# A two-layer graph network: single-row transfers for a few tiles, sums laid out by relation, loads moved

## The diff under test

In laps 5, 10, 15 and 20 of each layer the last tile of slot 0 is fetched by SyncE, with 128 transfers of one row each, 26 issued per block, their row numbers read into registers 16 at a time. `sums` is ordered by relation, then node. The turning of the source numbers is a transpose and no longer a matmul with the identity. Layer 2's bias is added once to `x_sb` by VectorE and no longer by TensorE per block. The clearing of `sums` by a DMA becomes a memset of VectorE. The edge arrays are loaded by SyncE, the parameters behind the stores of the first rows. The loops over laps are unrolled on GpSimd, ScalarE, VectorE and SyncE. The start is ordered otherwise.

```diff
+ROWWISE_LAPS = (5, 10, 15, 20)
+ROWWISE_PER_LAP = 26
+        sums_of = sums[:, :].rearrange("p (r n) -> p r n", r=R)
+        rowwise_rows = sb("rowwise_rows", [P, 2, F])
...
         # SyncE
-            sp.wait_ge(sums_by_pool, 1)
-            sp.dma_start(sums[:, CLEAR_BY_ACT:], sums[:, 0:NODES * R - CLEAR_BY_ACT]).then_inc(sums_by_dma, 16)
+            sp.dma_start(dst_sb[:, :], dst).then_inc(edges_loaded, 16)
+            sp.dma_start(type_sb[:, :], edge_type).then_inc(edges_loaded, 16)
+            sp.dma_start(base_sb[:, :], window_base).then_inc(edges_loaded, 16)
...
+            def gather_rowwise(l, first, count):
+                values = []
+                for row in range(first, min(first + count, P * len(ROWWISE_LAPS))):
+                    i, p = row // P, row % P
+                    if p == 0:
+                        buffer = rowwise_buffer(l, i)
+                        if i >= 2:
+                            sp.wait_ge(windows_summed[l], ROWWISE_LAPS[i - 2] * SLOTS + 1)
+                        elif l == 1:
+                            sp.wait_ge(windows_summed[0], ROWWISE_LAPS[i - 2 + len(ROWWISE_LAPS)] * SLOTS + 1)
+                    if not values:
+                        run = min(INDEX_RUN - p % INDEX_RUN, first + count - row)
+                        _, loaded = nc.values_load_multi_w_load_instructions(
+                            rowwise_index[i:i + 1, p:p + run], engines=[mybir.EngineType.SP], ...)
+                        values = list(loaded)
+                    sp.dma_start(rowwise_rows[p:p + 1, rowwise_buffer(l, i), :], rows[l][ds(values.pop(0), 1), :]
+                                 ).then_inc(rowwise_gathered[l][i], 16)
...
+                if fin is regular_finish[l]:
+                    gather_rowwise(l, 0, 2 * ROWWISE_PER_LAP)
+                    for b in range(LAST):
+                        gather_rowwise(l, (b + 2) * ROWWISE_PER_LAP, ROWWISE_PER_LAP)
+                        store_block(l, fin, b)
...
         # GpSimd
-                for k in range(GROUP - by_matmul(l, lap, s)):
+                for k in range(GROUP - by_matmul(l, lap, s) - rowwise(l, lap, s)):
                     gather_tile(l, s, k, rows_gathered[l][s])
...
-                with pool.Fori(MATMUL_FROM[l], LAPS) as lap:
+                for lap in range(MATMUL_FROM[l], LAPS):
...
         # VectorE
-                nc.vector.tensor_tensor(sums[:, ds(cols[j], COLS)], sums[:, ds(cols[j], COLS)],
-                                        window_ps[s % 2][:, j * COLS:(j + 1) * COLS],
-                                        ALU.add).then_inc(window_added[l], 1)
+                its_sums = sums_of[:, :, ds(cols[j], NODES_IN_WINDOW)]
+                nc.vector.tensor_tensor(its_sums, its_sums, window_ps[s % 2][:, j * COLS:(j + 1) * COLS]
+                                        .rearrange("p (r n) -> p r n", r=R), ALU.add).then_inc(window_added[l], 1)
...
+            nc.vector.memset(sums[:, CLEAR_BY_ACT:], 0.0).then_inc(sums_cleared, 1)
...
                     if l == 0 and is_static(lap) and lap == 1:
                         edge_regularity()
+                        dve.wait_ge(params_loaded, 96)
+                        own = x_sb[:, :].rearrange("p (b f) -> p b f", f=F)
+                        nc.vector.tensor_tensor(own, own, b_sb[1][:, None, :].to_broadcast([P, BLOCKS, F]), ALU.add
+                                                ).then_inc(x_biased, 1)
...
         # TensorE
+                    if k == GROUP - 1 and rowwise(l, turn, s):
+                        i = ROWWISE_LAPS.index(turn)
+                        pe.wait_ge(rowwise_gathered[l][i], 16 * P)
+                        of = rowwise_rows[:, rowwise_buffer(l, i), :]
...
-                    last = nc.tensor.matmul(sources_ps[:, k * P:(k + 1) * P],
-                                            source_cols[:, k:k + 1].to_broadcast([P, P]), identity[:, :],
-                                            start=True, stop=True)
+                    last = nc.tensor.transpose(sources_ps[:, k * P:(k + 1) * P],
+                                               source_cols[:, k:k + 1].to_broadcast([P, P]), identity[:, :])
...
-                nc.tensor.matmul(product[:, 0:F], ones[0:1, :], b_sb[l][:, :], start=True, stop=False)
+                if l == 0:
+                    nc.tensor.matmul(product[:, 0:F], ones[0:1, :], b_sb[l][0:1, :], start=True, stop=False)
...
-                block_sums = sums[:, b * BCOLS:(b + 1) * BCOLS].rearrange("p (n r) -> p r n", r=R)
                 for r in range(R):
-                    last = nc.tensor.matmul(product[:, 0:F], block_sums[:, r, :], W_sb[l][:, r * F:(r + 1) * F],
+                    last = nc.tensor.matmul(product[:, 0:F], sums_of[:, r, b * P:(b + 1) * P], W_sb[l][:, r * F:(r + 1) * F],
                                             start=False, stop=(r == R - 1))
```

More of the change, by code:

```diff
@@ L90, in gnn_kernel @@
         sums = sb("sums", [P, NODES * R])
+        sums_of = sums[:, :].rearrange("p (r n) -> p r n", r=R)
         W_sb = [sb(f"W_sb{l}", [P, R * F]) for l in range(2)]
         root_sb = [sb(f"root_sb{l}", [P, F]) for l in range(2)]
-        b_sb = [sb(f"b_sb{l}", [1, F]) for l in range(2)]
+        b_sb = [sb(f"b_sb{l}", [P, F]) for l in range(2)]
         src_sb = sb("src_sb", [P, TILES], i32)
@@ L171, in gnn_kernel @@
         select_by_dve = sem("select_by_dve")
+        rowwise_indexed = sem("rowwise_indexed")
+        rowwise_gathered = [[sem(f"rowwise_gathered{l}_{i}") for i in range(len(ROWWISE_LAPS))] for l in range(2)]
         std_set = sem("std_set")
-        sums_by_dma = sem("sums_by_dma")
-        sums_by_pool = sem("sums_by_pool")
         sums_cleared = sem("sums_cleared")
@@ L269, in raw_groups, with rowwise, rowwise_so_far, rowwise_buffer @@
             return RAW_GROUPS if l == 0 else 0
+        def rowwise(l, lap, s):
+            return s == 0 and lap in ROWWISE_LAPS
+        def rowwise_so_far(lap):
+            return sum(before <= lap for before in ROWWISE_LAPS)
+        def rowwise_buffer(l, i):
+            return (l * len(ROWWISE_LAPS) + i) % 2
         def raw_tile(t):
@@ L294, in _ @@
                              ).then_inc(rows_stored, 16)
+            for l, (w, root, b) in enumerate(((W1, root1, b1), (W2, root2, b2))):
+                sp.dma_start(W_sb[l][:, :], w).then_inc(params_loaded, 16)
+                sp.dma_start(root_sb[l][:, :], root).then_inc(params_loaded, 16)
+                sp.dma_start(b_sb[l][:, :], b.partition_broadcast(P)).then_inc(params_loaded, 16)
+            sp.dma_start(constants_sb[:, FIRST_CONSTANTS:], constants[:, FIRST_CONSTANTS:]).then_inc(last_constants_loaded, 16)
@@ new lines, in _ @@
+            sp.dma_start(rowwise_index[:, :], rowwise_src).then_inc(rowwise_indexed, 16)
+            def gather_rowwise(l, first, count):
[11 more added lines that the diff above has]
+                        _, loaded = nc.values_load_multi_w_load_instructions(
+                            rowwise_index[i:i + 1, p:p + run], engines=[mybir.EngineType.SP], min_val=0,
+                            max_val=N_NODES - 1,
+                            skip_runtime_bounds_check_because="a source node, an index of the gathers as well")
+                        values = list(loaded)
+                    sp.dma_start(rowwise_rows[p:p + 1, rowwise_buffer(l, i), :], rows[l][ds(values.pop(0), 1), :]
+                                 ).then_inc(rowwise_gathered[l][i], 16)
@@ new lines, in store_block @@
+            def store_block(l, fin, b):
+                made, goes = (h_rows[1], rows[1]) if l == 0 else (out_sb, out_rows)
+                sp.wait_ge(fin["staged"], b + 1)
+                sp.dma_start(goes[ds(b * P, P), :], made[:, ds(b * F, F)]).then_inc(fin["stored"], 16)
+                if fin is regular_finish[0]:
+                    sp.dma_start(sums_of[:, :, ds(b * P, P)], zeros[:, :].rearrange("p (r n) -> p r n", r=R)
+                                 ).then_inc(fin["sums_released"], 16)
@@ L296, in store @@
             def store(l, fin):
                 made, goes = (h_rows[1], rows[1]) if l == 0 else (out_sb, out_rows)
[L298 to L304, removed]
+                if fin is regular_finish[l]:
[3 more added lines that the diff above has]
+                        store_block(l, fin, b)
+                else:
+                    with sp.Fori(0, LAST) as b:
+                        store_block(l, fin, b)
@@ L307, in store @@
                 sp.wait_ge(fin["stored"], 16 * BLOCKS)
+            sp.wait_ge(rowwise_indexed, 16)
+            sp.wait_ge(rows_stored, 16 * CHUNKS)
             sp.wait_ge(zeros_ready, 1)
@@ L318, in _ @@
             nc.gpsimd.memset(ones[:, :], 1.0).then_inc(ones_ready, 1)
-            nc.gpsimd.memset(sums[:, 0:CLEAR_BY_POOL], 0.0).then_inc(sums_by_pool, 1)
+            nc.gpsimd.memset(sums[:, 0:CLEAR_BY_POOL], 0.0).then_inc(sums_cleared, 1)
             pool.wait_ge(src_loaded, 16)
@@ L385, in chunk_rows @@
```

(82 more changed lines are left out.)

36 lines of the change are left out of this document (13 added, 23 removed).

## What the kernel has to compute

```python
# x [3125, 128], 50,000 edges sorted by dst, 4 relations, all fp32
h  = relu(layernorm(x))
ew = (edge_weight - min) / (max - min + 1e-8)
def conv(h, W, root, bias):
    m = sum((edge_type == r)[:, None] * (h[src] @ W[r]) for r in range(4)) * ew[:, None]
    return segment_sum(m, dst, 3125) + h @ root + bias
out = x + conv(relu(conv(h, W1, root1, b1)), W2, root2, b2)
```

## Where the time went without the edit

| | |
|---|---|
| median of 3 runs | 852.15 us (852.0 to 854.39) |
| profiled execution: own time, span | 852.26 us, 850.3 us |
| granted TensorE clock, share of full speed | 0.991 |
| PE busy | 794.6 us (93%), 5945 matmuls |
| DVE, ACT busy | 662.5 us (78%), 594.9 us (70%) |
| POOL busy | 612.2 us (72%), 651 instructions |
| chain that ended last | PE 73%, DVE 12%, issue 5%, DVEq 3%, POOL 2%, ACT 2% |

### Its profile

How to read it: one execution, slowest core, us unless ns; L and a number is a source line. 1 busy time by engine, 2 the same in 40 slices (tenths; PEclk the granted TensorE clock), 3 DMA queues, 4 the chain that set the end, 5 groups by cost and what they waited for, 6 DMA issues and landing times.

```text
span 850.3 us, 21304 instructions
## 1 busy us (share of the span) xinstructions
PE 794.6 (93%) x5945; PEld 764.4 (90%) x5945; DVE 662.5 (78%) x998; ACT 594.9 (70%) x1923; POOL 612.2 (72%) x651
## 2 busy tenths in 40 slices
PE   0568999999999999999978999999999999999997
PEld 0468999999999999999978999999999999999997
DVE  7657788788778878887748887888788778878872
ACT  7776777777777777777667776776677677666762
POOL 7676777777777777777727777777777777777773
PEclk9999999999999999999989999999999999999999
DMA  8322222222222222222212222222222222222221
GB/s 309 105 53 62 76 69 69 81 69 69 67 82 69 68 82 70 68 67 84 69 52 54 54 60 56 57 59 56 56 57 59 56 57 59 56 57 56 59 57 37
DMA packets 36877, 59.68 MB, mean 70 GB/s; under 512 B 11812, under 2 KB 22288, under 8 KB 36688
## 3 DMA queue, kind: packets, MB, share of 16 engines
q0 software_dynamic: 20608, 42.25, 19.1%
q1 hardware_dynamic: 15632, 15.81, 5.4%
q10 hardware_dynamic: 576, 0.70, 0.3%
HBM read 45.95 MB, written 4.84 MB: 60 GB/s over the span
## 4 chain that ended last, share of the span: by engine, by line
PE 73%; DVE 12%; issue 5%; DVEq 3%; POOL 2%; ACT 2%; DMA 1%; ACTq 0%; POOLq 0%
PE gather_ps L892 24%; PE window_ps L857 15%; PE edge_ps L892 14%; DVE source_onehot L627 10%; PE block_ps L947 10%; PE other_block_ps L907 5%; PE block_ps L927 2%; PE block_ps L925 2%; POOL h_rows L324 2%; DVEq L598 1%; DVE sums L608 1%; DVEq L608 1%; ACT select L428 1%; DVE gathered L638 1%; ACT select L421 1%
## 5 line engine op out<-in xcount | busy, mean ns | idle before, releaser
L329 POOL DMA_INDIRECT gathered<-rows,slot_index x628 | 593.8, 945 | 220.2 <-issue 198.9
L627 DVE TENSOR_TENSOR source_onehot<-other_block_ps,constants_sb 128x1664 fp32r<-128x1664 f32 (+1 forms) x276 | 497.6, 1818 | 36.2 <-PE other_block_ps L907 30.4
L428 ACT ACTIVATE select<-select,weight,minus_weight 128x96 f32<-128x96 f32 x766 | 295.5, 456 | 38.6 <-ACT select L421 36.6
L892 PE MATMUL gather_ps<-parts,source_onehot 128*128 128x256 f32 x2300 | 309.7, 288 | 0.3 <-DVE source_onehot L627 0.3
L892 PEld LDWEIGHTS gather_ps<-parts,source_onehot 128*128 128x128 f32 x2300 | 284.8, 191 | 0.5 <-DVE source_onehot L627 0.5
L421 ACT ACTIVATE select<-constants_sb,key 128x96 f32<-128x96 f32 x766 | 225.0, 364 | 0.0
L857 PE MATMUL window_ps<-select,gathered 128*128 128x96 f32 x1532 | 199.9, 274 | 4.7 <-ACT select L428 2.7
L857 PEld LDWEIGHTS window_ps<-select,gathered 128*128 128x128 f32 x1532 | 189.9, 194 | 6.0 <-issue 4.8
L608 DVE TENSOR_TENSOR sums<-sums,window_ps 128x96 f32 x392 | 98.5, 251 | 102.9 <-PE window_ps L857 70.4
L892 PE MATMUL edge_ps<-parts,source_onehot 128*128 128x256 f32 x1150 | 162.2, 293 | 6.8 <-DVE parts L646 3.5
L892 PEld LDWEIGHTS edge_ps<-parts,source_onehot 128*128 128x128 f32 x1150 | 145.6, 194 | 15.6 <-DVE source_onehot L627 11.9
(11 more groups left out here) (85 smaller groups left out, 212.1 us busy)
## 6 DMA issues: line engine op xcount, KB each, us to landing
gathered<-rows,slot_index POOLq DMA_INDIRECT x628, 2.5
sums<-zeros SPq DMA_DIRECT2D x24, 256.0 KB, 2.9
x_sb<-x_blocks SPq DMA_DIRECT2D x5, 320.0 KB, 8.2
sums<-sums SPq DMA_DIRECT2D x1, 1600.0 KB, 12.5
rows<-h_rows SPq DMA_DIRECT2D x5, 320.0 KB, 6.4
rows<-h_rows SPq DMA_DIRECT2D x24, 64.0 KB
out_rows<-h_rows SPq DMA_DIRECT2D x24, 64.0 KB
W_sb<-W SPq DMA_DIRECT2D x2, 256.0 KB
```

The lines of the kernel that those rows point to most:

```text
L329: nc.gpsimd.indirect_dma_start(out=gathered[:, s, k, :], out_offset=None, in_=rows[l], in_offset=bass.IndirectOffsetOnAxis(ap=slot_index[: ...
L428: last = nc.scalar.activation(select[:, s, k, :], select[:, s, k, :], ACT.Relu, bias=weight[:, ds(g * GROUP + k, 1)], scale=minus_weight[: ...
L627: nc.vector.tensor_tensor(source_onehot[:, blocks, :], sources_ps[:, None, k * P:(k + 1) * P].to_broadcast([P, count, P]), node_id[:, bloc ...
L892: last = nc.tensor.matmul(gather_ps[q // len(HALVES)][:, 0:PARTS * F], source_onehot[:, b, :], parts[l][:, b, :, :].rearrange("p q f -> p ...
```

## Forecast, written ahead of the run

The prediction took GpSimd's row gathers to bound both layers. Gathers -10, unrolling -1, layer ends -6 and the start +3 summed to -14 us, so 838 us, with 829 to 850 us in 8 cases of 10.

## On the chip

The kernel now needs 2.5% less time.

| | before | after |
|---|---|---|
| median | 853.15 us (852.0 to 854.39, 4 runs) | 831.45 us (830.51 to 832.51, 4 runs) |
| ratio, 95% interval | | 0.9746 (0.9723 to 0.9768) |
| profiled execution: own time, span | 852.26, 850.3 us | 832.51, 830.6 us |
| PE busy | 794.6 us (93%) | 720.6 us (87%) |
| POOL busy | 612.2 us (72%) | 608.2 us (73%) |

The kernel is faster by 21.7 us, where 14 were forecast; 831.45 us lies in the range. Four groups of the page after; the first and the third answer to the earlier trace rows. The relation matmuls (now L1003) fell from 396 to 281 ns, the gathers (now L381) kept their length, TensorE's window sums (now L907) stand idle 54.1 us, most of it for gathered rows, and the turning shows 138 records in place of 276.

A forecast was written before the change was run, and what follows sets the result against it.

The forecast's parts named there:

- GpSimd's row gathers bound both layers: Both layers: gathers of 945 ns with 0.30 us of issue between them, a pitch of 1.25 us, were taken to set the time.
- 318 pitches that fill layer 2: Layer 2, first to last gather: 318 x 1.25 us already fills the 398.2 us, so GpSimd hardly ever stands still.
- Speeding TensorE alone gives little: TensorE, nearly as full: its last window sums begin about 3 us after the last gather, so its relief alone gains little.
- Unrolling GpSimd's loop: GpSimd's loop over laps: unrolling saves only about 1 us, because the pitches already fill the time between layer 2's gathers.
- Eight gathers at 1.25 us: GpSimd, both layers: four gathers fewer in each layer save 8 x 1.25 = 10 us.
- Behind each layer's last gather: Each layer's end: 1.2 us of TensorE's lag and 1.7 us of shorter relation matmuls saved, 2 x 2.9 = 6 us.
- The start: Start of layer 1: VectorE's bias addition and a memset ahead of window sums that an index hangs on cost +3 us.
- The pass that adds the bias: VectorE at the start: adding the bias over 3,200 columns, estimated at 3.5 us, within the start's +3 us.
- The feared way to slower: 1,024 single-row transfers disturb 620 gathers by 0.06 us each: 37 us more, kernel at 875 us; slower given 0.08.

## Review

### Why the prediction had the direction and the range, and missed what set the pace of layer 1

**Main cause.** In the kernel before, TensorE set the pace of layer 1: its laps took 16.57 us, with no idle time between matmuls, where GpSimd's 13 gathers needed 16.22 (one starts 1.2475 us after the other, a pitch). The change shortened TensorE's lap to 15.05 to 15.7 us where nothing else held it. Eight relation matmuls, which now read `sums` in one run instead of with a stride of four, went from 2.03 to 1.06 us, the turning of the sources from 0.91 to 0.51 us; layer 2 also lost its bias matmul. Some 0.24 us a lap come from something else in the change and stay open. That passed the pace to GpSimd, from which the change also took eight gathers.

With TensorE's work put back and all else kept, the kernel took 847.6 us, so 16.2 of the 21.7 us hang on that relief. In the traces 11.3 us of it lie in layer 1 and 2.7 us in layer 2. With the single-row transfers alone left out the kernel took 841.3 us, so they are worth 9.8 us beside the relief. With both put back it took 850.3 us, so without the relief they were worth 2.7 us at most (1.0 us by the ratios to the kernel before on each chip).

**The failed step: "GpSimd's row gathers bound both layers".** The forecast took this from 318 pitches that fill layer 2, and for layer 2 it was nearly right: the gathers alone need 396.7 of 398.17 us there. TensorE's laps of 16.63 us were the longer ones, but GpSimd, gaining 0.4 us a lap, met its wait only in the last three. With neither relief nor transfers in the changed kernel, layer 2 took 410.0 us from its first gather to the end; relief alone made it 409.5, transfers alone 406.0. Layer 1 was not looked at, and there the step fails: GpSimd waited 0.34 us more than the usual 0.30 before one gather in each of 19 laps. The trace calls that wait "issue"; the gather started 0.98 us after the start of the copy of its index, lap by lap, as it did where the trace names the index. "Speeding TensorE alone gives little" fails with it: without any transfers, the relief took the kernel from 850.3 to 841.3 us.

**Unrolling GpSimd's loop, forecast at 1 us.** Alone, in the kernel before, it gave nothing: 853.4 against 853.5 us. It was priced from the time in layer 2 that the pitches left over, and that was mostly three waits at the layer's end, 1.1 us. Layer 1 had 19 more, 6.5 us. All of them, 7.6 us, went with TensorE's relief and not with the loop. This is the term by which the sum fell short, 14 us against 21.7.

**Eight gathers at 1.25 us, forecast at 10 us.** Right in size, as the run without the transfers shows (9.8 us), but in layer 1 on a condition that the forecast didn't see: with TensorE's work as before, four transfers took 0.9 us off layer 1 and 4.0 us off layer 2.

**Behind each layer's last gather, forecast at 2.9 us, measured at 1.9 and 1.95 us.** The relation matmuls there took 1.97 us for 8 in place of 2.13, not 1.1. Freed, TensorE waited 2.7 us for rows in the last lap of layer 1, its granted clock fell from 1.00 to 0.62 and 0.50 in the next stretches of 6 us, half of 2.4 GHz, and the end ran at 1.2 GHz. With 44 unused matmuls in the waits of each layer's end the clock stayed at 1.00, the same 8 took 1.08 us, the two stretches were 4.85 and 3.1 us shorter than in the kernel before, and the kernel took 829.5 us. The Trainium skill (TensorE: Matmul & The Clock Gate, What's actually happening) says that the throttled clock is the default and that activity releases it; the trace agrees.

**The start, forecast at +3 us, measured at about +2.** The first gather of layer 1 came 2.7 us earlier; the stores of the first rows are now ahead of the parameters. Then GpSimd lost some 4.4 us more than before: from first to last gather 389.82 us less 304 pitches of 1.2475 us are 10.6 us lost after the change, and 396.94 less 308 pitches are 12.7 us before, of which 6.5 are the waits of the laps. The pass that adds the bias was sized rightly, 3.48 us for an estimate of 3.5, but it did more: a gather beside it took 3.83 us in place of 0.94, and later ones waited for their indices. Cut into one block a lap, the kernel took 826.7 us, 4.7 us less, and that gather 0.94 us. The loss between the gathers was then 5.1 us, less than the 6.2 of before, so that pass was the whole loss of the new start.

**The sum, and luck.** In the profiled executions 10 us of gathers, 7.6 us of waits and 3.9 us at the ends, less 1.7 us at the start, make 19.8 us; the spans differ by 19.7. The forecast gave nothing to the relief between the first and the last gather. That its sum still fell inside its range, near the lower end, is partly luck: its largest term, the gathers, was worth its price in layer 1 only through that relief.

**The feared way to slower, transfers that disturb the gathers,** did not show: the mean gather went from 945 to 951 ns over 620, most of it the one of 3.83 us at the bias pass, and the run without the transfers was slower.

### What to carry to other kernels

- Two engines near saturation: before naming the one that bounds, take the distance between the same instruction in neighbouring laps of each, in each layer. The one whose laps are constant and longer than the other's sum of pitches sets the pace, and a buffer can hide that from the other for twenty laps.
- That doesn't yet price its relief: the next engine takes over. In layer 2 TensorE had the longer lap too (16.63 against 16.22 us), but the gathers nearly filled the layer, and its relief alone was worth 0.5 us there, against 8.7 us in layer 1.
- Idle time called "issue" that is longer than its usual value once a lap can be a wait; compare its end with the last write of what the instruction reads, and test the loop by unrolling it alone.
- Relief of the pacing engine and of the next one add up to more than their sum: from 850.3 us, 9.0 and 2.7 us alone made 18.9 us together (0.9%, 0.1% and 2.0% by the ratios). Price them as a pair, and expect the clock of a TensorE that now waits to fall just where its work comes last.

### What the runs showed of the hardware that was not expected

- A weight load of 128x128 fp32 took 327 ns when it read SBUF with a stride of four elements and 198 ns in one run; the matmul records went from 396 to 281 ns. VectorE's adds over 96 columns took a median of 253 ns in runs of 24 and 331 ns with a stride of four in SBUF.
- A VectorE addition of two SBUF operands held up an indirect DMA of GpSimd for as long as it ran: 3.83 us for a gather beside the pass of 3.48 us, 0.94 us where that pass was cut. In all five traced kernels with the pass that gather ended 0.82 us behind the pass's end, wherever in it the gather had begun. The one-hot builds of VectorE, which read one of their operands from PSUM, run beside gathers of 0.94 us. The Trainium skill (SBUF — State Buffer, Who interferes with whom) says that a "DVE instruction with two SBUF inputs contends with a GpSimd instruction that reads SBUF"; this trace agrees, for a DMA whose indices lie in SBUF.
- SyncE issued 26 transfers of one row, with their row numbers read into registers, in 12.70 us, 0.49 us each (11.95 to 13.26 us in the neighbouring blocks), beside GpSimd's gathers, which kept 0.94 us.
- A gather of GpSimd started 0.97 to 1.00 us after the start of the 0.19 us copy that wrote its index.
